# A switch-unit stack, attention and an fp8 FFN on one core: x loaded first by two queues, weight splits spread over steps 4 to 28, last layers in raster order, norms turned by plain and fp8 matmuls

**Profiler page.** How to read it: one execution, slowest core, us unless ns; L and a number is a source line. 1 busy time by engine, 2 the same in 40 slices (tenths; PEclk the granted TensorE clock), 3 DMA queues, 4 the chain that set the end, 5 groups by cost and what they waited for, 6 DMA issues and landing times. The chain is left out here.

```text
span 1233.4 us, 18394 instructions
## 1 busy us (share of the span) xinstructions
PE 1180.4 (96%) x5823; PEld 925.5 (75%) x5823; DVE 1028.6 (83%) x2090; ACT 926.2 (75%) x1845; POOL 894.3 (73%) x807
## 2 busy tenths in 40 slices
PE   3799999999999999999999999999999999899995
PEld 3577878888877878888788888888888877566663
DVE  1688888888888888888888888888888888749996
ACT  1677888878788787878878788787877877537774
POOL 3377877788777777777778787787877777336774
PEclk9899999999999999999999999999999999899998
DMA  9124444444444444401444444444544441000111
GB/s 215 33 76 111 122 103 103 128 114 118 103 105 126 116 115 103 103 1 45 110 103 115 116 125 107 103 123 113 124 104 103 126 108 24 1 1 21 27 28 33
DMA packets 88556, 112.64 MB, mean 91 GB/s; under 512 B 25595, under 2 KB 75276, under 8 KB 88460
## 3 DMA queue, kind: packets, MB, share of 16 engines
q1 hardware_dynamic: 87196, 107.32, 34.4%
q0 software_dynamic: 1264, 4.15, 1.2%
HBM read 57.96 MB, written 53.48 MB: 90 GB/s over the span
## 5 line engine op out<-in xcount | busy, mean ns | idle before, releaser
L305 ACT ACTIVATE hidden<-hidden,shift,scale 128x256 f32<-128x256 f32 x864 | 431.4, 539 | 181.3 <-DVE shift L433 181.3
L487 POOL TENSOR_TENSOR scale<-power,half_power 128x6 f32<-128x6 f32 x144 | 191.1, 1327 | 179.4 <-DVE power L424 176.5
L439 DVE TENSOR_TENSOR g_l<-hidden,g_h 128x512 fp32r<-128x512 f32 x432 | 294.6, 682 | 2.9 <-ACT g_h L315 2.9
L418 DVE BATCH_NORM_STATS2 stats<-hidden 128x6 f32<-128x512 f32 x432 | 283.9, 685 | 0.0
L315 ACT CAST g_h<-hidden 128x512 fp32r<-128x512 f32 x432 | 253.8, 587 | 21.8 <-ACT hidden L305 0.4
L493 POOL TENSOR_TENSOR xb_hl<-xb,xb_hl 64x512 fp32r<-64x512 f32 x144 | 187.3, 1301 | 71.2 <-DVE shift L433 44.6
L498 POOL TENSOR_TENSOR xa_l<-xa,xa_h 128x512 fp32r<-128x512 f32 x144 | 189.3, 1315 | 11.3
L577 PE MATMUL switched<-g_h,w2a_h 128*128 128x512 f32 x432 | 173.2, 401 | 5.9 <-ACT g_h L315 3.6
L586 PE MATMUL switched<-g_l,w2b 128*128 128x512 f32 x432 | 173.0, 400 | 0.4
L584 PE MATMUL switched<-g_h,w2b 128*128 128x512 f32 x432 | 172.1, 398 | 0.0
L578 PE MATMUL switched<-g_h,w2a_l 128*128 128x512 f32 x432 | 171.8, 398 | 0.0
(11 more groups left out here) (137 smaller groups left out, 1872.3 us busy)
## 6 DMA issues: line engine op xcount, KB each, us to landing
swap<-new_a SPq DMA_DIRECT2D x64, 512.0 KB, 2.8
xa<-swap SPq DMA_DIRECT2D x128, 192.0 KB, 3.3
swap<-new_b SPq DMA_DIRECT2D x64, 256.0 KB, 3.5
xb<-swap SPq DMA_DIRECT2D x64, 192.0 KB, 4.0
xa<-swap SPq DMA_DIRECT2D x64, 128.0 KB, 3.5
xb<-swap SPq DMA_DIRECT2D x64, 64.0 KB, 3.7
tok<-in_x_dram SPq DMA_DIRECT2D x32, 96.0 KB, 3.3
out_dram<-o SPq DMA_DIRECT2D x32, 96.0 KB, 2.3
```

The source lines that it names most:

```text
L305: nc.scalar.activation(hidden[:, k, t, :].rearrange("p (l b) -> p b l", b=2)[:, b], hidden[:, k, t, :].rearrange("p (l b) -> p b l", b=2)[ ...
L418: nc.vector.bn_stats(stats[:, k, t, :, :].rearrange("p b s -> p (b s)"), hidden[:, k, t, :]).then_inc(S["stat"], 1)
L439: nc.vector.tensor_tensor(g_l[:, k, t, :], hidden[:, k, t, :], g_h[:, k, t, :].bitcast(F32), ALU.subtract).then_inc(S["gl"], 1)
L487: nc.gpsimd.tensor_tensor(scale[:, st.slot(), :], power[:, st.slot(), :], half_power[:, :], ALU.pow).then_inc(S["rstd"], 1)
```

**Old kernel.**

| what | number |
|---|---|
| median of 3 runs | 1234.55 us (1233.28 to 1240.24) |
| profiled execution: time, span | 1235.23 us, 1233.4 us |
| granted clock over the span | 0.985 of full speed |
| busy share of the span, PE, DVE, ACT, POOL | 96%, 83%, 75%, 73% |
| 0 to 52 us: moved by DMA | 7.38 MB, of which x 3072 KB, weights of units 1 to 5 3360 KB |
| 30 to 40 and 40 to 50 us: granted clock | 0.79, 0.70 |
| 800 to 1000 us: busy of 200 us, PE, DVE, ACT, POOL | 200.00, 174.30, 160.79, 156.79 |
| last write of the last step (DVE xa L401) | 1073.20 to 1074.24 us |
| first matmul of the first sample's attention (PE small L1027) | 1085.51 us |
| first matmul of the last sample's attention (PE small L1027) | 1203.56 us |
| 1160 to 1180 us: busy of 20 us, PE, DVE, ACT, POOL | 19.05, 19.61, 15.45, 14.56 |

**Computes.**

```python
def _switch(x, W1, ln_b, W2, b2, rs):                 # 18 layers: 2 blocks x (4 + 4 + 1)
    B, L, U = x.shape
    h = x.reshape(B, L // 4, 4 * U)
    f = jnp.einsum('blu,uv->blv', h, W1)              # 192 -> 384
    f = f - jnp.mean(f, axis=1, keepdims=True) + ln_b
    f = f * jax.lax.rsqrt(jnp.mean(f * f, axis=1, keepdims=True) + LN_EPS)
    g = jax.nn.gelu(f, approximate=True)
    s = jnp.einsum('blv,vu->blu', g, W2) + b2         # 384 -> 192
    out = jax.nn.sigmoid(rs) * h + s * CAND_W
    return out.reshape(B, L, U)
...
seq = x.reshape(B, N, U)[:, flat]                     # x: (16, 32, 32, 48), Z order
for b in range(n_blocks):
    for _ in range(4): seq = _switch(seq, unit 0 of block b); seq = seq[:, ror]
    for _ in range(4): seq = _switch(seq, unit 1 of block b); seq = seq[:, rol]
    seq = _switch(seq, unit 2 of block b)
x = seq[:, inv].reshape(B, Wd, Ht, U)                 # back to raster order
t = _to_tokens(x)
t = t + _L1_attn_ref(_ln_t(t), ...)                   # 6 heads, no softmax: q (k^T v), then Wff
t = t + _L1_ffn_ref(_ln_t(t), ...)                    # 48 -> 192 -> 48, operands rounded to e5m2, sums to f16
```

**Change tried.** Ahead of the steps: the load of x is issued by two engines' queues, SyncE and ScalarE (samples 1, 3, 5, 7); only unit 0's weights are loaded beside it, and the load of units 1 to 5 is issued by GpSimd once all of x is in. The splits of units 1 to 5 are cut into 25 parts, one in each of the steps 4 to 28, before the wait for `shift_done` on ScalarE and before `shifts` on VectorE. The load of the second stage's weights is moved from ahead of step 0 to step 33. In the last three layers (steps 120 to 143) each of the high, low and keep operations that read `xa` or `xb` is two instructions of half the size, so that the tokens of the last layer lie in raster order, and the second stage's matmul with `to_raster` and the copy `digits` are gone. In the second stage the moments come from `bn_stats` (four per norm) in place of two sums and a squaring; the centring of the second norm moves from VectorE to GpSimd; half of the bias-and-relu moves from VectorE to ScalarE; the transposes of the norms become matmuls with the identity, in f32 and in fp8; the first sample's moments and most of the weights' turning are issued before the last step's end; a pipeline turn is dropped; and there are fewer warming matmuls.

```diff
+        parts = [(u, LEVELS, LOW_FIRST, ROR), (u + 1, 1, LOW_FIRST, ROL)]
+        if block < BLOCKS - 1:
+            parts += [(u + 1, LEVELS - 1, IN_ORDER, ROL), (u + 2, 1, IN_ORDER, STAY)]
+        else:
+            parts += [(u + 1, 1, IN_ORDER, ROL), (u + 1, 1, BY_ROWS[2], ROL), (u + 1, 1, BY_ROWS[4], ROL),
+                      (u + 2, 1, BY_ROWS[8], LAST)]
...
+def parts(layout):
+
+    return (0, 1) if layout in BY_ROWS.values() else (0,)
...
+    for rows, name in BY_ROWS.items():
+        if layout == name:
+            return v[:, 2 * part:2 * part + 2, :].rearrange("p c (n m) -> p n c m", n=rows)
...
+    for rows, name in BY_ROWS.items():
+        if layout == name:
+            return tile.rearrange("p (r n c m) -> p r n c m", r=2, n=rows, c=2)[:, part]
...
+    by_scalar = (1, 3, 5, 7)
+
+    def load_x(queue, b):
+
+        src = x[b].rearrange("(R r) (C c) h -> r R C (c h)", r=2, c=2)
+        for r in range(2):
+            queue.dma_start(tok[:, b, :, r, :], src[r]).then_inc(x_in[b // 2], 16)
+
+    splits = {4 + i: (1 + i // 5, i % 5) for i in range(5 * (NU - 1))}
+
...
-        sp.wait_ge(S["w_hi"], 4 * NU)
-        sp.wait_ge(S["w_lo"], 4 * NU)
-        prefetch(sp)
...
+            if st.n == 4 * GROUPS + 1:
+                sp.wait_ge(S["w_hi"], 4 * NU)
+                sp.wait_ge(S["w_lo"], 4 * NU)
+                prefetch(sp)
...
+            for i in parts(layout):
+                last = nc.scalar.copy(like(xa_h[:, k, :], layout, i), by_group(xa, st.pair(ahead), k, layout, i))
+            last.then_inc(S["xh"], 1)
...
+        for b in by_scalar:
+            load_x(act, b)
         for grp in range(GROUPS):
             turned_in(grp)
-            if grp == 1:
-
-                for ahead in (0, 1):
-                    landed(fixed_step(0), ahead)
-                    high_xa(fixed_step(0), ahead)
-                    high_xb(fixed_step(0), ahead)
-
-            if 2 <= grp <= NU:
-                split_high(grp - 1)
-
-        act.wait_ge(S["par_in"], 16 * 5)
-
-        nc.scalar.activation(sig_a[:, :], rs_a[:, :], ACT.Tanh, scale=0.5).then_inc(S["par_done"], 1)
-        nc.scalar.activation(sig_b[:, :], rs_b[:, :], ACT.Tanh, scale=0.5).then_inc(S["par_done"], 1)
-        nc.scalar.activation(warm[:, :], rs_a[:, 0:1], ACT.Gelu_apprx_tanh).then_inc(S["par_done"], 1)
+            if grp in (1, 2):
+
+                if grp == 1:
+                    act.wait_ge(S["init_a"], 4)
+                    act.wait_ge(S["init_b"], 4)
+                high_xa(fixed_step(0), grp - 1)
+                high_xb(fixed_step(0), grp - 1)
+            if grp in (3, 4):
+                split_high(0, 2 * (grp - 3))
+                split_high(0, 2 * (grp - 3) + 1)
+            if grp == 5:
+                params()
...
+            if n in splits:
+                split_high(*splits[n])
...
+            if grp in (3, 4):
+                for part in ((0, 1, 2), (3, 4))[grp - 3]:
+                    split_low(0, part)
+        params()
...
+            if st.n in splits:
+                split_low(*splits[st.n])
...
+        meanwhile(dve)
...
-        load_units(1, NU - 1)
...
-            nc.gpsimd.tensor_tensor(
-                like(xb_hl[PB:P, k, :], layout), by_group(xb, st.pair(ahead), k, layout),
-                like(xb_hl[0:PB, k, :].bitcast(F32), layout), ALU.subtract).then_inc(S["xlb"], 1)
+            for i in parts(layout):
+                last = nc.gpsimd.tensor_tensor(
+                    like(xb_hl[PB:P, k, :], layout, i), by_group(xb, st.pair(ahead), k, layout, i),
+                    like(xb_hl[0:PB, k, :].bitcast(F32), layout, i), ALU.subtract)
+            last.then_inc(S["xlb"], 1)
...
+        pool.wait_ge(x_in[GROUPS - 1], 64)
+        load_units(1, NU - 1)
...
+        for _ in range(6):
+            nc.tensor.matmul(switched[:, 0, 0:P], perm_sb[:, :], perm_sb[:, :], start=True, stop=True)
...
-NORM_1, ATTEND, NORM_2, EXPAND, REDUCE = 1, 2, 3, 4, 5
+NORM_1, ATTEND, NORM_2, EXPAND, REDUCE = 0, 1, 2, 3, 4
...
+                pool.wait_ge(V["moments"][1], SPOTS // 2 * (s + 1))
+                nc.gpsimd.tensor_tensor(centred[:, k, 1, :, :], normed(s),
+                                        moments[:, k, 1, :, 1].unsqueeze(2).to_broadcast([P, SPOTS, CH]), ALU.subtract).then_inc(V["centred"][1], 1)
                 inverse_root(s, k, 1)
-
+            if t.has(NORM_2):
+                s, k = t.i - NORM_2, t.slot(NORM_2)
+                pool.wait_ge(V["centred"][1], s + 1)
                 pool.wait_ge(V["rstd"][1], s + 1)
-                nc.gpsimd.tensor_tensor(norm[:, k, 1, :, 0:CH], centred[:, k, 1, :, :],
-                                        rstd[:, k, 1, :].unsqueeze(2).to_broadcast([P, SPOTS, CH]), ALU.mult).then_inc(V["norm"][1], 1)
+                nc.gpsimd.tensor_tensor(norm_8[:, k, :, 0:CH], centred[:, k, 1, :, :],
+                                        rstd[:, k, 1, :].unsqueeze(2).to_broadcast([P, SPOTS, CH]), ALU.mult, saturate=False).then_inc(V["norm"][1], 1)
...
-        def square(s, k, which):
-            act.wait_ge(V["centred"][which], s + 1)
-            nc.scalar.activation(squares[:, k, which, :, :], centred[:, k, which, :, :], ACT.Square).then_inc(V["squares"][which], 1)
...
+        def first_weights():
+
+            act.wait_ge(S["turned_w"], 2)
             for lo, hi, by in ((0, 6, float(HEAD) ** -0.5), (6, 9, 1.0), (9, 18, 1.0)):
                 bank, at = head_at(lo)
                 heads = head_banks[bank][0:HEAD, at:at + 56 * (hi - lo)].rearrange("p (h n) -> p h n", n=56)
                 nc.scalar.mul(qkv_t[:, lo:hi, :], heads[:, :, 0:AUG], by).then_inc(S["qkv_t"], 1)
+            act.wait_ge(S["zeroed"], 6)
+            nc.scalar.copy(w2_t[:, :, :], turned[0:HH, at_w2:at_w2 + 2 * CH].rearrange("p (t n) -> p t n", t=2), saturate=False).then_inc(S["w_done"], 1)
...
+            act.wait_ge(S["h_16"], 4 * s + 2 * half + 2)
+            if s >= 2:
+
+                act.wait_ge(S["h_q"], 2 * (s - 2) + half + 1)
+            nc.scalar.activation(h_b[:, k, 1, cols], h_16[:, k, 1, cols], ACT.Relu, bias=b1_q[:, 1:2]).then_inc(S["h_b1"], 1)
...
-                nc.scalar.copy(digits[:, t.slot(0), :], turned[:, 0:SPOTS * CH]).then_inc(S["digits"], 1)
...
+    def take_moments(s, k, which):
+
+        for j in range(0, SPOTS, 2):
+            nc.vector.bn_stats(moments[:, k, which, j:j + 2, :].rearrange("p e m -> p (e m)"),
+                               normed(s)[:, j:j + 2, :].rearrange("p e c -> p c e")).then_inc(V["moments"][which], 1)
+
+    def variance(dve, s, k, which):
+        dve.wait_ge(V["moments"][which], SPOTS // 2 * (s + 1))
+        nc.vector.tensor_scalar(spread[:, k, which, :], moments[:, k, which, :, 2], 1.0 / CH, LN_T_EPS, ALU.mult, ALU.add).then_inc(V["spread"][which], 1)
+
+    def centre(s, k, which):
+
+        nc.vector.tensor_tensor(centred[:, k, which, :, :], normed(s),
+                                moments[:, k, which, :, 1].unsqueeze(2).to_broadcast([P, SPOTS, CH]), ALU.subtract).then_inc(V["centred"][which], 1)
+
+    def moments_first(dve):
+
+        dve.wait_ge(S["tok"], 1)
+        take_moments(0, 0, 0)
+        variance(dve, 0, 0, 0)
+        centre(0, 0, 0)
+
     def vector(dve):
-        def sum_up(s, k, which):
-
-            nc.vector.tensor_reduce(total[:, k, which, :], normed(s), AX.X, ALU.add).then_inc(V["total"][which], 1)
-
-        def centre(s, k, which):
-
-            dve.wait_ge(V["total"][which], s + 1)
-            nc.vector.scalar_tensor_tensor(centred[:, k, which, :, :], total[:, k, which, :].unsqueeze(2).to_broadcast([P, SPOTS, CH]),
-                                           -1.0 / CH, normed(s), ALU.mult, ALU.add).then_inc(V["centred"][which], 1)
-
...
-                nc.tensor.matmul(turned[:, 0:SPOTS * CH], to_raster[:, :], digits[:, k, :], start=True, stop=True).then_inc(S["raster"], 1)
...
-                keep_warm(y_ps[:, :], 12)
-            if t.i == BATCH + 1:
+                pe.wait_ge(conv["evac_a"], STEPS)
+                keep_warm(y_ps[:, :], 4)
...
-                    done = nc.tensor.transpose(norm_ps[:, j * PAD:(j + 2) * PAD],
-                                               norm[:, k, 0, j:j + 2, :].rearrange("p j c -> p (j c)"), eye[:, :])
+                    done = nc.tensor.matmul(norm_ps[:, j * PAD:(j + 2) * PAD],
+                                            norm[:, k, j:j + 2, :].rearrange("p j c -> p (j c)"), eye[:, :], start=True, stop=True)
...
-                    done = nc.tensor.transpose(norm_ps[:, j * PAD:(j + 2) * PAD],
-                                               norm[:, k, 1, j:j + 2, :].rearrange("p j c -> p (j c)"), eye[:, :])
+                    done = nc.tensor.matmul(norm_ps[:, j * PAD:(j + 2) * PAD],
+                                            norm_8[:, k, j:j + 2, :].rearrange("p j c -> p (j c)"), eye_8[:, :], start=True, stop=True)
...
-                    keep_warm(y_ps[:, :], 3)
+                    keep_warm(y_ps[:, :], 1)
```

(119 more changed lines are left out.)

152 lines of the change are left out of this document (71 added, 81 removed).

**Forecast.** It took TensorE to never run dry in the steps and GpSimd to limit the second stage's turns; 1234.5 - 25 (opening) + 5 (steps) - 11 (turns) - 6 (gap) = 1197.5 us, predicted as 1198, range 1184 to 1214.

**Effect.** The edit saved 3.4% of the run time.

The changed kernel takes 1195.66 us, the median of 4 runs (1195.58 to 1198.27), against 1237.39 us for the kernel before in the same session (1233.28 to 1243.5). The ratio is 0.9664, with a 95% interval of 0.9616 to 0.9712. The profiled execution of the changed kernel took 1195.58 us, with a span of 1193.8 us; the span of before was 1233.4 us, so 39.6 us of span have to be found.

What follows compares the result with a forecast made beforehand.

Steps and rivals of the forecast that it cites:

- The forecast of 26 us: Opening: first product near 26 us instead of 51.06, x no longer sharing the transfer, splits not between the copies; minus 25 us.
- Its scaling, 3.9/7.4 of 32.8 us: Opening: of the 32.8 us in which x is issued only 3.9/7.4 is needed, so x is in by about 21 us.
- The steps: Steps: 25 split parts mostly vanish in VectorE's wait (2 us allowed), GpSimd's slack takes halved operations' overhead (3 us allowed).
- The way on which it could have become slower: Last 24 steps: half-size GpSimd operations cost as much as whole ones, 9.6 us a step, plus 64 us, near 1261; slower 0.03.
- The gap ahead of the second stage: Last step to first attention, 11.3 us: loses the weights' turning, eight warming matmuls and one norm; minus 6 us.
- The turns: Second stage: GpSimd becomes the limit at 7.1 us a turn instead of VectorE's 7.8; 15 turns save 11 us.

**Why the prediction was right in its sum and wrong in three of its terms.**

**The main cause.** The kernel is faster mainly because its first product starts at 26.24 us instead of 51.06: 24.8 of the 39.6 us. The forecast said 26 us, minus 25, for the reason that x no longer shares the transfer with the later weights and that their splits no longer stand between the copies. The size held, and the reason held in part. With the load of units 1 to 5 put back beside x, the first product came at 39.35 us, and the kernel took 1208.81 us instead of 1195.66: the shared transfer is 13.1 of the 24.8 us. With the splits put back as well it came at 40.10 us, only 0.75 us later. The other 11 us need two things that the forecast did not name. One is a wait: before, ScalarE stood 7.31 us, until 34.11, for a signal that SyncE gives only after its last issue of x. With this wait alone changed in the kernel before, the first product came at 45.59 us, 5.5 us earlier (the kernel's time, 0.9968 of before, did not leave the scatter, as the clock fell in the turns of the profiled run). The other is the second queue: with x issued by SyncE alone the changed kernel started its first product at 29.96 us, 3.7 us later, and took 1199.86 us, some 4 us more. The way from 45.59 to 40.10 us holds this queue and the order of the first high parts and of the warming matmuls; how they share it was not tried singly.

These shares hold for this order of the runs. The 0.75 us of the splits was measured where ScalarE no longer waits for SyncE and two queues bring x. In the kernel before, the wait held them up too: VectorE then worked without a gap from 37.76 to 50.64 us, some 10 of these 12.9 us on splits, and the first product waited for the copy at their end. So there the splits did stand on the way, as the forecast said; what the kernel before gains without them alone was not tried.

The forecast of 26 us came out right because it was added up from the new kernel's own terms. Its scaling, 3.9/7.4 of 32.8 us, is 17.3 us of issuing, and 18.2 were measured; it had x in by 21 us, and GpSimd, which waits for all of x, went on at 21.75 us. What had held the old opening up did not enter.

**The steps: plus 5 forecast, plus 0.4 measured.** The forecast put the splits into VectorE's wait for the power and the halved operations into GpSimd's slack, and allowed 5 us for friction. The allowance was too large: the stretch from the first product to the last step's power took 1010.61 us against 1010.23. With the parts of the splits taken out of the steps again it took 1011.1 us, and in four other profiles of kernels with these steps 1008.0 to 1010.0, so nothing of their cost shows. The wait for the power shrank from 0.77 to 0.36 us a step, GpSimd's wait in the last layers from 1.12 to 0.25, and a step stayed at 6.96 to 7.0 us. The way on which it could have become slower, half-size operations at the price of whole ones, did not arise: 745 ns against 1313. The price of halving was 1.13 times for the subtraction and 1.43 times for the keep.

**The gap ahead of the second stage: minus 6 forecast, minus 11.7 measured.** The term was mis-sized. From the last step's power to the first attention it took 24.22 us before and 12.53 after. The forecast counted the weights' turning, eight warming matmuls and one norm at their durations, and overlooked that the clock was down there. The stretch of the kernel before (first fence) stands at a granted clock of 0.66 for 20 us, that of the changed kernel (second) at 1.00:

```profile
1065.00:1085.00 20.00, 16.63 (x80) 11.82 (x81) 9.31 (x18) 7.15 (x18) 2.10 (x3) 0.66 0.00 0
```

```profile
1042.00:1050.00 8.00, 7.26 (x60) 5.20 (x59) 6.81 (x21) 4.45 (x14) 1.81 (x1) 1.00 0.00 1
```

A mean of 0.66 over 20 us is 13.6 us at a granted clock of 0.50. The change moved the work ahead of the last step's end, but that does not keep the clock up by itself: in all five other profiles of kernels that share this part, the clock fell there. With the centring on VectorE, with one queue for x and with the norm turned by transposes it was at 0.50 for some 3.4 us (0.83 over the 10 us from 1040 to 1050), and the gap took 13.3 to 13.5 us; in the two runs with the load put back beside x it was so for some 6.8 us (0.76 from 1050 to 1055 and 0.56 from 1055 to 1060 us with the load alone), and the gap took 15.1 us. The 12.53 us is the lowest of six, so up to 2.5 of the 11.7 us hang on whether the clock falls there. By the same rows, 2.5 us for 6.8 us at the lower clock, the 13.6 us of the kernel before would be worth some 5 us. This is an estimate: no run held the clock up in the kernel before.

**The turns: minus 11 forecast, minus 2.8 measured.** This step failed. It said that GpSimd would become the limit at 7.1 us a turn, with its two powers at the 3.94 us of before. The powers fell to 1.65 us each, and GpSimd waits 1.09 us a turn for VectorE. With the second norm's centring given back to VectorE, GpSimd waited 1.75 us a turn, and the undisturbed turn became longer, 7.46 against 7.26 us. So GpSimd is not the limit. The trace's chain of waits for an undisturbed turn, 7.22 us, runs over TensorE and then, from 1123.60 to 1127.60 us, over ScalarE, among it 0.59 us of the bias-and-relu that the change had moved there from VectorE. The forecast had no term for ScalarE's added work. The chain does not hold the turning of the first norm: with that made 0.5 us shorter, by transposes, an undisturbed turn stayed at 7.26 us, and TensorE waited 0.68 us for ScalarE in it instead of 0.18. Without the falls of the clock the 15 turns would have taken 109.0 us, 9.0 less than before: some 2 of the missing 8.2 us are the limit that was named wrong. The other 6.2 went to TensorE's clock, which the forecast had held at full speed: it fell to 1.2 GHz, a granted clock of 0.50, around 1108 and again after 1160 us, each time after TensorE had waited more than usual (busy 1.65 of 2 us from 1103 to 1105, and 1.02 of 2 us from 1158 to 1160), and the turns took 9.71, 8.93 and 9.5 us instead of 7.3. Two runs bear out that it is the clock: with the centring on VectorE no fall occurred in the turns up to 1160 us, and in spite of slower turns the kernel took 1190.19 us; with the first norm turned by transposes the clock fell more often, and the kernel took 1200.17 us. Over the four runs of each kernel the mean granted clock goes the same way: 0.992 to 0.993, 0.984 to 0.990 for the changed kernel, and 0.973 to 0.978. Why one pattern of waits brings a fall and another does not stays open: with the centring on VectorE TensorE was even less busy (18.96 of 20 us from 1100 to 1120 us).

This bears on a part of the change that costs TensorE time: turning the norm by matmuls takes 1.09 us a turn against 0.59 by transposes, and yet the kernel with transposes is not faster. The Trainium skill, "TensorE: Matmul & The Clock Gate", section "Part 4: PE-mode transpose", states that a transpose does not count as busy time for the clock in the same way as a matmul does. The run with the transposes agrees (granted clock 0.50 from 1150 to 1160 us with TensorE busy all of the 10 us), but it can't tell this from the plainer reading that TensorE had half a microsecond less work a turn and so more idle time; against the strict form of the rule stands the kernel before, which turned both norms by transposes and kept a granted clock of 1.00 from 1100 to 1200 us:

```profile
1100.00:1200.00 100.00, 95.46 (x991) 64.19 (x990) 94.56 (x232) 73.30 (x161) 71.38 (x49) 1.00 0.09 22
```

On the queues, the same skill, "DMA: Bandwidth & Descriptors", sections "Issuing engines are not separate DMA queues" and "Rules for kernel authors", says that transfers issued by several engines run on the same 16 DMA engines, and that spreading them only saves the issue time. The trace agrees in that SyncE's issues fall from 32 to 24; here that saving was worth 3.7 us of the first product, since the DMA engines were not yet full between 5 and 10 us (share 0.90 with one queue, 1.31 with two).

That the sum was near (1198 forecast, 1195.66 measured) is in part luck: errors of 4.6 us (steps) and 5.7 us (gap) in one direction met one of 8.2 us (turns) in the other.

**What to carry to other kernels.**

Ahead of the first product, ask what the first data share the transfer with, and then look for signals that are given only behind a row of issues: here the shared load was worth 13 us and one such wait 5.5 us, while the splits between the copies were worth 0.75 once nothing held them up. What a cause is worth depends on which others are still there, so take them away one at a time and say in which kernel. Operations put exactly into an engine's known wait (0.77 us a step) were free 25 times over. When the turn of a pipeline is made shorter, look at the granted clock turn by turn: an undisturbed turn of 7.26 us averaged 7.68, and a slower turn of 7.46 without falls was the faster kernel.

**What the runs showed of the hardware that I had not expected.**

- GpSimd's power of 128x8 elements took 1.97 us in the turns of before (3.94 for two) and 1.65 to 1.67 in the changed kernel's and in the run with the centring on VectorE (3.34 for two). What VectorE does beside it differs; the cause was not isolated.
- Half-size operations on GpSimd cost 745 ns against 1313 (128x256 and 128x512, subtraction) and 562 against 784 (multiply and add).
- Four matmuls of the norm's turning in f32 took 1.09 us in the chain, as eight instructions, against 0.59 us for four transposes and 0.33 us for the same in fp8.
- A fall of the clock in the turns lasted some 7 us at or near a granted clock of 0.5 and cost 2 to 4 us; falls came at nearly the same turns in the profiles of the changed kernel and of the three runs that changed only its opening (the seventh to ninth turn, and one of the last two).
